# A gather and attention stage on one core: quads of tiles with nine row gathers, twelve slots, and own rows weighed on ScalarE

## The chip, the cores and the metric

The program runs on one core of a Trainium2 chip. The metric is the device time of one execution, in microseconds (us). Lower is better. The engines are called as in the profile: PE is TensorE's matmul, PEld its weight load, DVE is VectorE, ACT is ScalarE, POOL is GpSimd, SP is SyncE.

## What is computed

The reference takes 8192 nodes with 256 features and a sparse 8192 x 8192 adjacency matrix of int32 (each entry is one with chance 0.000244, so a row has two neighbours on average). Two layers follow each other, each on a normalised and rectified input:

```python
h = jnp.maximum(_layernorm(x, axis=-1), 0.0)
x = x + _L0_gnn_ref(h, adj, w_self, w_neigh)     # relu(h @ w_self.T + (adj @ h[:, 0]) * sum(w_neigh))
h = jnp.maximum(_layernorm(x, axis=-1), 0.0)
x = x + _L1_gnn_ref(h, adj, W, a_l, a_r)
...
mask = A + jnp.eye(n, dtype=A.dtype) > 0
Wh = (H @ W).reshape(n, N_HEADS, D_K)
e = jax.nn.leaky_relu(sl[:, :, None] + sr.T[None, :, :], negative_slope=NEG_SLOPE)
e = jnp.where(mask[:, None, :], e, -jnp.inf)
alpha = jnp.nan_to_num(jax.nn.softmax(e, axis=2), nan=0.0)
out = jnp.einsum('nhm,mhd->nhd', alpha, Wh).reshape(n, OUT_DIM)
return jax.nn.elu(out)
```

The second layer is an attention over each node's neighbours and itself, with four heads of 64 columns.

## The kernel before, in words

The kernel has two large stages. The **fill stage** streams the adjacency matrix (256 MB) once, in 64 tiles of 128 rows. TensorE packs each tile's ones, VectorE finds up to 16 neighbours of a row and sorts them into keys, and the first layer's result and the row table (264 columns: 256 of `H @ W`, four right scores, four left scores) are made and written to DRAM behind the stream. The first neighbour of a row is its "direct" neighbour. All further neighbours of a tile's rows are "extras": they are packed one after the other into lists of 128 places, two lists to a tile (`CHUNKS = 2`). A pair of tiles shares one list, so a pair has three (`EDGES`). The map from rows to places is kept as 0/1 matrices in `maps_all`.

The **attend stage** works on 32 pairs of tiles. Its functions are lists of instructions for one pair, and `run_pairs` writes them out for each engine in the order of a table of (function, lag): at step s the engine does function f for pair s minus its lag. Each engine runs its own list strictly in order, and the engines meet only at semaphores. Of one pair:

- SP brings its own rows (`own_rows`) into `G[..., 0, :]`, POOL gathers by `indirect_dma_start` one direct row for each of both tiles into `G[..., 1, :]` and the three lists into `E`: five gathers (`gather`, L939).
- DVE places the right scores of the listed rows (`place`, L1048), PE scatters them to the rows (`scatter`, L957), DVE adds, masks, takes the leaky ReLU and the maximum (`score_extra` L1057, `mask` L1063, `leaky` L1067, `highest` L1071, `shift` L1075), ACT takes the exponential (`exps`, L1014).
- DVE sums and inverts (`sum_exps` L1079, `invert` L1083) and multiplies into weights (`weights`, two instructions, L1087 and L1089). PE spreads the weights of the extras to the places of the lists (`spread`, L970), DVE selects and collapses them (`select` L1102, `collapse` L1106).
- DVE weighs the own and the direct rows (`weigh_direct`, L1097, 1024 elements to a partition) and the listed rows (`weigh_extra`, L1112, 768 elements). PE sums both in PSUM: `mix_direct` (L982, two matmuls with the identity, 512 columns each) and then `mix_edges` (L989, four matmuls of 256 columns).
- ACT takes the part below zero of the ELU (`elu_low`, L1023 and L1025, into SBUF), DVE adds X (`add_x`, L1121) and subtracts it (`take_low`, L1128), and SP writes the pair.

The tables of order before are `(scatter, 0), (spread, 1), (mix_direct, 1), (mix_edges, 1)` on PE, `(list_rows, 0), (unfold_maps, 2), (elu_low, 4), (exps, 2)` on ACT, and on DVE the one that the diff shows. G, E and the maps have four buffers (`RING2 = 4`): the gathers of pair t wait for the mix of pair t - 4. The fp32 matmuls leave two records each in the trace.

If a pair's lists overflow, or a row has more neighbours than slots, a separate slow path redoes the whole tile.

## Time and profile before

| | |
|---|---|
| median of three runs | 976.91 us (970.14 to 978.44) |
| span of the profiled execution | 966.0 us, which leaves 10.9 us of the median around the span |
| fill stage, to the last packed block | about 0 to 706 us |
| its drain, to the first gather of the attend stage | 706 to 735 us |
| attend stage | 735 to 966 us |
| engines in the attend stage, 840 to 865 us | DVE 24.2, PE 21.9, POOL 19.2, ACT 10.6 us busy of 25 |

Of the profiled execution only the span is printed, so its own time is taken as the median, which ends as the span does plus 10.9 us. An instruction's duration runs from its start to its last write. The next instruction of the same engine often starts earlier, so the distance from start to start is what an instruction costs its engine, and the end is what another engine waits for.

### The profile page before, as it was taken

To read this page: it belongs to the slowest core of one execution; us is meant where nothing else is said; L and a number is where in the kernel's file an instruction comes from. 1 tells how busy PE (TensorE), PEld (TensorE's weight loads), DVE (VectorE), ACT (ScalarE), POOL (GpSimd) and SP (SyncE) were. 2 spreads that over 40 slices of the span, in tenths; PEclk is the share of its full clock that TensorE was granted. 3 is DMA by queue.
4 is the path that set the end of the run, shared out by engine and by line. 5 is a ranking of instruction groups with operands and counts; after the bars stand their busy time and mean duration, and the time that the engine had idled before them with its cause. 6 is when DMAs were issued, how large, how long until landed. Compare 5 with 4: busy or idle time off the path is not lost.

```text
span 966.0 us, 14091 instructions
## 1 busy us (share of the span) xinstructions
PE 721.0 (75%) x3473; PEld 464.1 (48%) x3474; DVE 728.1 (75%) x2968; ACT 344.3 (36%) x1225; POOL 361.2 (37%) x430
## 2 busy tenths in 40 slices
PE   1268878767877787777788687777872888888886
PEld 1024545444544554454455454445551656655654
DVE  6666777766777677677667677766763899999997
ACT  1022343333334334334333333433343334433442
POOL 0023233223223223322322232233234777777770
PEclk9988998998989899999879999898986899999999
DMA  9999999999999999999999999999703466666552
GB/s 296 408 424 419 418 421 425 420 423 423 418 423 423 421 421 423 420 402 414 423 399 418 416 401 417 398 423 407 310 21 107 122 172 161 167 166 171 162 162 67
DMA packets 68467, 321.98 MB, mean 333 GB/s; under 512 B 13743, under 2 KB 47628, under 8 KB 52000
## 3 DMA queue, kind: packets, MB, share of 16 engines
q1 hardware_dynamic: 44160, 293.88, 74.9%
q0 software_dynamic: 13824, 17.44, 7.7%
q10 hardware_dynamic: 10400, 9.74, 3.1%
q8 instruction: 30, 0.49, 0.2%
q14 instruction: 53, 0.43, 0.1%
HBM read 308.25 MB, written 17.07 MB: 337 GB/s over the span
## 4 chain that ended last, share of the span: by engine, by line
DMA 60%; DVE 18%; PE 12%; issue 6%; SPq 2%; ACT 1%; POOL 0%; ACTq 0%; POOLq 0%; DVEq 0%
DMA big<-in_adj_dram 59%; PE p_pack L694 9%; DVE big L1112 3%; DVE big L1128 2%; SPq L252 2%; DVE big L1121 2%; DVE p_cnt L1106 1%; DVE big L1079 1%; DMA x_rows<-in_x_dram 1%; ACT big L1014 1%; DVE big L1071 1%; DVE big L1075 1%; DVE big L1102 1%; DVE big L1063 1%; DVE big L1087 1%
## 5 line engine op out<-in xcount | busy, mean ns | idle before, releaser
L694 PE MATMUL p_pack<-big,pack_w 128*128 128x512 fp8e5 x1024 | 291.7, 433 | 148.0 <-DMA big<-in_adj_dram 136.0
L305 POOL DMA_INDIRECT h0g<-h_table,nbr x192 | 192.1, 1001 | 473.8 <-ACT nbr L542 371.0
L694 PEld LDWEIGHTS p_pack<-big,pack_w 128*128 128x128 fp8e5 x1024 | 100.5, 104 | 288.1 <-issue 201.9
L939 POOL DMA_INDIRECT big<-row_table,lists x160 | 159.6, 998 | 63.2 <-issue 40.2
L376 DVE MAX8 tops<-p_pack 128x8 f32<-128x256 f32 x128 | 48.9, 423 | 129.7 <-PE p_pack L694 129.5
L510 ACT ACTIVATE nbr<-keys 128x1 uint32<-128x1 f32 x64 | 13.0, 203 | 350.6 <-DVE keys L411 350.6
L657 PE MATMUL p_u<-wselfT,big 128*128 128x256 f32 x256 | 70.9, 402 | 0.0
L681 PE MATMUL p_row<-w_gat_and_heads,big 128*128 128x264 f32 x256 | 68.1, 389 | 0.6 <-ACT rows L586 0.6
L570 ACT ACTIVATE big<-x_rows,nm,rs 128x256 f32<-128x256 f32 x64 | 38.4, 600 | 62.1 <-DVE nm L482 61.6
L989 PE MATMUL p_u<-big 128*128 128x256 f32 x192 | 48.0, 393 | 14.0 <-DVE big L1112 14.0
L1014 ACT ACTIVATE big<-big 128x136 f32<-128x136 f32 x32 | 10.1, 316 | 132.6 <-DVE big L1075 132.6
L630 PEld LDWEIGHTS p_u<-beyond,mapT 128*128 128x128 f32 x256 | 47.7, 235 | 20.1 <-issue 8.0
L989 PEld LDWEIGHTS p_u<-big 128*128 128x128 f32 x192 | 34.9, 191 | 37.9 <-DVE big L1112 33.6
L380 DVE FIND_INDEX8 found<-tops,p_pack 128x8 uint32<-128x256 f32 x128 | 52.6, 423 | 0.0
L957 PE MATMUL p_hT<-big 128*128 128x60 f32 x256 | 36.0, 286 | 20.5 <-DVE big L1048 16.1
L657 PEld LDWEIGHTS p_u<-wselfT,big 128*128 128x128 f32 x256 | 48.6, 211 | 4.5
L982 PE MATMUL p_u<-big,ident 128*128 128x512 f32 x96 | 48.4, 628 | 0.0
L957 PEld LDWEIGHTS p_hT<-big 128*128 128x128 f32 x256 | 32.7, 199 | 31.8 <-DVE big L1048 16.7
L681 PEld LDWEIGHTS p_row<-w_gat_and_heads,big 128*128 128x128 f32 x256 | 44.0, 192 | 5.2 <-issue 0.9
L630 PE MATMUL p_u<-beyond,mapT 128*128 128x16 f32 x256 | 40.4, 273 | 2.8 <-DVE mapT L456 2.7
L662 PEld LDWEIGHTS p_u<-h0g,map 128*128 128x128 f32 x256 | 39.1, 193 | 3.4
L1097 DVE TENSOR_TENSOR big<-big,p_pack 128x1024 f32<-128x1024 f32 x32 | 39.1, 1221 | 1.1
(152 smaller groups left out, 1396.5 us busy)
## 6 DMA issues: line engine op xcount, KB each, us to landing
big<-in_adj_dram SPq DMA_DIRECT2D x128, 2048.0 KB, 18.2
row_table<-rows ACTq DMA_DIRECT2D x64, 132.0 KB, 9.5
big<-row_table SPq DMA_DIRECT2D x32, 264.0 KB, 2.9
x_rows<-in_x_dram SPq DMA_DIRECT2D x8, 1024.0 KB, 12.9
out_dram<-big SPq DMA_DIRECT2D x32, 256.0 KB, 2.7
h0g<-h_table,nbr POOLq DMA_INDIRECT x192, 6.2
big<-row_table,lists POOLq DMA_INDIRECT x160, 3.0
big<-in_L_gnn_w_self_dram ACTq DMA_DIRECT2D x1, 256.0 KB, 5.1
```

The source lines that it names most:

```text
L305: nc.gpsimd.indirect_dma_start(out=h0g[r][:, j:j + 1], out_offset=None, in_=h0_dram[:, :], in_offset=bass.IndirectOffsetOnAxis(ap=nbr[r][: ...
L376: nc.vector.max(tops[r][:, 8 * half:8 * half + 8], p_pack[:, half * WIN:(half + 1) * WIN]).then_inc(search_step, 1)
L380: last = nc.vector.max_index(found[r][:, 8 * half:8 * half + 8], tops[r][:, 8 * half:8 * half + 8], p_pack[:, half * WIN:(half + 1) * WIN])
L630: last = nc.tensor.matmul(p_edge[:, c * SLOTS:(c + 1) * SLOTS], mapT[t % 2][:, c * P:(c + 1) * P], beyond[r][:], start=True, stop=True)
L657: nc.tensor.matmul(p_first[:, 0:D], hT[t % 2][:, c * P:(c + 1) * P], wselfT[:, c, :], start=(c == 0), stop=(c == DC - 1))
L662: last = nc.tensor.matmul(p_first[:, D:D + 1], map_[r][:, c * P:(c + 1) * P], h0g[r][:, DIRECT + c:DIRECT + c + 1], start=(c == 0), stop=( ...
L681: last = nc.tensor.matmul(p_row[:, 0:ROW], gT[t % 2][:, c * P:(c + 1) * P], wx[:, c, :], start=(c == 0), stop=(c == DC - 1))
L694: last = nc.tensor.matmul(p_pack[:], pack_w[:, block_no, :], low_bytes(n % HALVES)[:, i, :], start=(block_no == 0), stop=(block_no == BLOC ...
L939: nc.gpsimd.indirect_dma_start(out=dst, out_offset=None, in_=row_dram[:, :], in_offset=bass.IndirectOffsetOnAxis(ap=lists[r][:, n:n + 1], ...
L957: last = nc.tensor.matmul(of_pair(p_ext)[:, a], edges_to_rows(r, a, c), placed_sr[r][:, a + c], start=(c == 0), stop=(c == CHUNKS - 1))
L982: nc.tensor.matmul(both, ident[:], G[r][:, :, j, 0:D], start=(j == 0), stop=False)
L989: last = nc.tensor.matmul(both[:, a], edges_to_rows(r, a, c), E[r][:, a + c, 0:D], start=False, stop=(a == 1 and c == CHUNKS - 1))
```

## The change

The change touches the bookkeeping of the lists, the slots and the order of the attend stage.

- **Quads.** Four tiles now share five lists instead of two times three. The order in which the tiles are filled is 0, 1, 3, 2 of each quad (`tile_of`); the inner tiles' places begin behind the outer ones' (one more small matmul and a wider instruction in `first_places` and `map_extras`). The first pair of a quad gathers two direct rows and three lists, the second two direct rows and two lists: nine gathers for two pairs. `E` is a ring of three quads, `placed_sr` of two. Since a list is still needed by the second pair, the first pair's weighed rows go to a buffer of their own, `W`.
- **Slots.** 16 are still found, 12 are kept: `EXTRA` goes from 15 to 11 and `CAND` from 17 to 13, so the score instructions have 104, 88 or 132 elements for 136, 120 or 180.
- **Weights.** One DVE instruction over all 13 candidates in place of two.
- **Own and direct rows.** `weigh_direct` (one DVE instruction, 1024 elements) goes. ACT scales the own rows in eight copies of 64 columns with a scale read per partition (`weigh_own`), and DVE adds the weighed direct rows in eight instructions of 64 columns with a scalar read per partition (`sum_direct`), at the end of its step. PE's `mix_direct` is then one matmul of 512 columns in place of two, and it comes behind `mix_edges`.
- **ELU.** The second ELU instruction writes PSUM (`p_pack`), and `take_low` reads it there.
- **Order.** ACT has `elu_low` with lag 5, `weigh_own` with lag 3, and `unfold_maps` one step earlier (lag 1).

```diff
-SLOTS = 16
+FOUND = 16
+SLOTS = 12
...
-        E = [of_big(EDGES, ROW) for _ in range(RING2)]
+        E = [of_big(QUAD_LISTS, ROW) for _ in range(RINGE)]
+        W = of_big(EDGES, D)
...
+                for a in range(2):
+                    ask(r, a, G[r][:, a, 1, :])
+                for n, m in enumerate(range(QUAD_LISTS)[new_lists(r)]):
+                    ask(r, 2 * DIRECT + n, E_of(k, r)[:, m, :])
...
-            def mix_direct(k, r):
-
+            def mix_edges(k, r):
                 t = pair_no(k, r)
-                pe.wait_ge(direct_weighed, t + 1)
+                pe.wait_ge(weighed, t + 1)
...
+            def mix_direct(k, r):
+
+                pe.wait_ge(direct_weighed, pair_no(k, r) + 1)
+                both = p_mix[r][:].rearrange("p (a d) -> p a d", a=2)
+                nc.tensor.matmul(both, ident[:], G[r][:, :, 1, 0:D], start=False, stop=True).then_inc(mixed, 1)
+            run_pairs(pe, (scatter, 0), (spread, 1), (mix_edges, 1), (mix_direct, 1))
...
+            def weigh_own(k, r):
+                act.wait_ge(mix_step, (pair_no(k, r) + 1) * MIX)
+                for a in range(2):
+                    for h in range(HEADS):
+                        of_head = slice(h * DK, (h + 1) * DK)
+                        last = nc.scalar.activation(G[r][:, a, 0, of_head], G[r][:, a, 0, of_head], ACT.Copy,
+                                                    scale=pr[r][:, a, 0, h:h + 1])
+                last.then_inc(own_weighed, 1)
+            run_pairs(act, (list_rows, 0), (elu_low, 5), (weigh_own, 3), (unfold_maps, 1), (exps, 2))
...
+                nc.vector.tensor_tensor(pr[r], pr[r], heads(rden[r], CAND), ALU.mult).then_inc(mix_step, 1)
+
+            def sum_direct(k, r):
+                t = pair_no(k, r)
+                dve.wait_ge(own_weighed, t + 1)
+                for a in range(2):
+                    for h in range(HEADS):
+                        of_head = slice(h * DK, (h + 1) * DK)
+                        last = nc.vector.scalar_tensor_tensor(G[r][:, a, 1, of_head], G[r][:, a, 1, of_head],
+                                                              pr[r][:, a, 1, h:h + 1], G[r][:, a, 0, of_head],
+                                                              ALU.mult, ALU.add)
+                last.then_inc(direct_weighed, 1)
...
-            run_pairs(dve, (place, 0), (sum_exps, 1), (score_direct, 0), (invert, 1), (add_x, 3), (weights, 1), (weigh_direct, 1),
+            run_pairs(dve, (place, 0), (sum_exps, 1), (score_direct, 0), (invert, 1), (add_x, 3), (weights, 1),
                 (take_low, 3), (score_extra, 0), (select, 1), (mask, 0), (collapse, 1), (leaky, 0),
-                (weigh_extra, 1), (highest, 0), (shift, 0))
+                (weigh_extra, 1), (highest, 0), (shift, 0), (sum_direct, 1))
```

On DVE, in the steady part of the attend stage of the kernel before, this stands in a row (from `add_x` of pair s - 3 to `highest` of pair s):

```order
L1121 SCALAR_TENSOR_TENSOR big<-p_u,x_rows 128x512
L1087 TENSOR_TENSOR big<-big 128x2x60
L1089 TENSOR_TENSOR p_pack<-big 128x16
L1097 TENSOR_TENSOR big<-big,p_pack 128x4x256
L1128 TENSOR_TENSOR big<-big 128x512
L1057 TENSOR_TENSOR big<-p_hT,big 128x2x60
L1102 TENSOR_TENSOR big<-p_gT,onehot_all 128x180
L1063 TENSOR_TENSOR big<-big 128x136
L1106 TENSOR_REDUCE p_cnt<-big 128x12
L1067 SCALAR_TENSOR_TENSOR big<-big 128x136
L1112 TENSOR_TENSOR big<-big,p_cnt 128x3x256
L1071 TENSOR_REDUCE big<-big 128x8
```

In the changed kernel the same part reads, from `add_x` (L1197) to `weigh_extra` (L1187), `highest`, `shift` (L1146) and `sum_direct` (L1166):

```order
L1197 SCALAR_TENSOR_TENSOR big<-p_u,x_rows 128x512
L1158 TENSOR_TENSOR big<-big 128x104
L1204 TENSOR_TENSOR big<-big,p_pack 128x512
L1128 TENSOR_TENSOR big<-p_hT,big 128x2x44
L1174 TENSOR_TENSOR big<-p_gT,onehot_all 128x132
L1134 TENSOR_TENSOR big<-big 128x104
L1178 TENSOR_REDUCE p_cnt<-big 128x12
L1138 SCALAR_TENSOR_TENSOR big<-big 128x104
L1187 TENSOR_TENSOR big<-big,p_cnt 128x3x256
L1142 TENSOR_REDUCE big<-big 128x8
L1146 TENSOR_TENSOR big<-big 128x104
L1166 SCALAR_TENSOR_TENSOR big<-big 128x64 x7
```

The instruction of 1024 elements between the weights and `take_low` is gone, and eight of 64 elements stand behind `shift` (the first of them is a row of its own in the order, with the wait).

On PE, for the same pair, the matmuls with the identity stood between `spread` (L970) and `mix_edges` (L989) before:

```order
L957 MATMUL p_hT<-big 128x60 x4
L970 MATMUL p_gT<-big 128x60 x4
L982 MATMUL p_row<-big,ident 128x512 x2
L989 MATMUL p_row<-big 128x256 x4
L957 MATMUL p_hT<-big 128x60 x4
```

Now one matmul with the identity (L1049) stands between `mix_edges` (L1042) and the next pair's `scatter` (L1017); `spread` is L1030:

```order
L1017 MATMUL p_hT<-big 128x44 x4
L1030 MATMUL p_gT<-big 128x44 x4
L1042 MATMUL p_row<-big 128x256 x4
L1049 MATMUL p_row<-big,ident 128x512
L1017 MATMUL p_hT<-big 128x44 x4
```

It moved from a place where it had two engines' work beside it to the end of the pair's chain.

## Rows read from the trace of the kernel before

**Rows 1.** The page, busy tenths and granted clock in 40 slices of 24.15 us.

```profile
PEclk9988998998989899999879999898986899999999
DMA  9999999999999999999999999999703466666552
```

**Rows 2.** Stretches: busy us (and instructions) of each engine, granted clock, DMA share, GB/s.

```profile
50.00:700.00 650.00, 500.53 (x2442) 314.17 (x2443) 468.62 (x2217) 237.68 (x970) 191.05 (x245) 0.90 1.00 413
740.00:765.00 25.00, 16.43 (x64) 12.24 (x64) 13.83 (x42) 5.30 (x14) 19.11 (x20) 0.65 0.37 96
840.00:865.00 25.00, 21.89 (x111) 15.18 (x110) 24.23 (x65) 10.57 (x24) 19.21 (x20) 1.00 0.62 168
```

**Rows 3.** Timeline of POOL: start, duration, what, idle before it; first and last of 160.

```profile
735.25 1.00 POOL L939 DMA_INDIRECT big<-row_table,lists  x1 [14.74 <-ACT lists L1002]
...
942.37 0.99 POOL L939 DMA_INDIRECT big<-row_table,lists  x1 [0.30 <-issue]
```

**Rows 4.** Timeline of DVE over one pair's step.

```profile
861.34 0.34 DVE L1048 TENSOR_TENSOR big<-onehot_all,big 128x180 f32<-128x180 f32 x1
861.80 0.40 DVE L1079 TENSOR_REDUCE big<-big 128x8 f32<-128x136 f32 x1
...
863.14 0.17 DVE L1089 TENSOR_TENSOR p_pack<-big 128x16 f32<-128x16 f32 x1
863.34 1.22 DVE L1097 TENSOR_TENSOR big<-big,p_pack 128x1024 f32<-128x1024 f32 x1
864.48 0.68 DVE L1128 TENSOR_TENSOR big<-big 128x512 f32<-128x512 f32 x1
...
865.27 0.33 DVE L1102 TENSOR_TENSOR big<-p_gT,onehot_all 128x180 f32<-128x180 f32 x1
...
866.35 0.94 DVE L1112 TENSOR_TENSOR big<-big,p_cnt 128x768 f32<-128x768 f32 x1
867.22 0.38 DVE L1071 TENSOR_REDUCE big<-big 128x8 f32<-128x136 f32 x1
867.63 0.30 DVE L1075 TENSOR_TENSOR big<-big 128x136 f32<-128x136 f32 x1
867.85 0.34 DVE L1048 TENSOR_TENSOR big<-onehot_all,big 128x180 f32<-128x180 f32 x1
```

**Rows 5.** Timeline of ACT in the same step.

```profile
861.45 0.32 ACT L1014 ACTIVATE big<-big 128x136 f32<-128x136 f32 x1 [3.84 <-DVE big L1075]
...
861.86 1.03 ACT L1010 CAST big<-maps_all 128x1024 f32<-128x1024 uint8 x1
```

**Rows 6.** Timeline of PE in the same step (x counts records, two to a matmul).

```profile
860.83 1.99 PE L989 MATMUL p_u<-big 128*128 128x256 f32 x8 [0.63 <-DVE big L1112]
862.99 1.07 PE L957 MATMUL p_hT<-big 128*128 128x60 f32 x8 [0.16 <-issue]
863.90 1.06 PE L970 MATMUL p_gT<-big 128*128 128x60 f32 x8
864.79 1.94 PE L982 MATMUL p_u<-big,ident 128*128 128x512 f32 x4
```

**Rows 7.** Groups of PE, 765 to 955 us: busy us, mean ns of one record.

```profile
L989 PE MATMUL p_u<-big 128*128 128x256 f32 x177 | 44.2, 392 | 13.7 <-DVE big L1112 13.7
L982 PE MATMUL p_u<-big,ident 128*128 128x512 f32 x88 | 42.7, 608 | 0.0
```

**Rows 8.** Groups of DVE in the fill stage, 50 to 700 us; L456 has a scalar per partition.

```profile
L456 DVE SCALAR_TENSOR_TENSOR mapT<-places_row,above,from_first 128x256 f32<-128x256 f32 x62 | 30.0, 484 | 2.2
...
L470 DVE SCALAR_TENSOR_TENSOR x_rows<-big,x_rows 128x256 f32<-128x256 f32 x59 | 25.0, 425 | 2.0
```

**Rows 9.** Timeline of ACT in the fill stage; L550 has scale and bias per partition.

```profile
298.92 0.59 ACT L550 ACTIVATE big<-x_rows,nmr,rstd 128x256 f32<-128x256 f32 x1
299.41 0.35 ACT L559 COPY big<-p_hT 128x256 f32<-128x256 f32 x1
299.66 0.37 ACT L578 COPY big<-p_gT 128x256 f32<-128x256 f32 x1
```

**Rows 10.** Timeline: the scatter of the second pair, early in the attend stage.

```profile
750.20 1.96 PE L957 MATMUL p_hT<-big 128*128 128x60 f32 x8 [4.42 <-DVE big L1048]
```

More of the change, by code:

```diff
@@ L397, in sort @@
                 wait_alone(dve, searched, t + 1)
[L398 removed]
+                first, second = bits[r][:, 0:FOUND], bits[r][:, FOUND:PAIR]
                 step(nc.vector.tensor_scalar(first, tops[r][:].bitcast(I32), EXP_MASK, None, ALU.bitwise_and), 1)
@@ L513, in list_neighbours @@
                     wait_alone(act, spread_ready, t - RING + 1)
-                nc.scalar.activation(beyond[r][:, 0:EXTRA], keys[r][:, SORTED + DIRECT:KEYS], ACT.Copy, bias=-NOWHERE
+                nc.scalar.activation(beyond[r][:, 0:EXTRA], keys[r][:, SORTED + DIRECT:KEPT], ACT.Copy, bias=-NOWHERE
                                      ).then_inc(beyond_ready, 1)
@@ L770, in vector_redo_dense_sums @@
-            step(nc.vector.tensor_scalar(listed2, listed, 0.5, None, ALU.is_gt), 5)
-            step(nc.vector.tensor_reduce(dense_sum[:], listed2, AX.X, ALU.add), 6)
-            step(nc.vector.tensor_copy(dense_count[:], dense_sum[:]), 7)
+            step(nc.vector.tensor_copy(counted, p_cnt[0:1, TILES:2 * TILES]), 2)
+            counts = counted.rearrange("p (q s) -> p q s", s=QUAD)
+            outer, within = counts[:, :, 0:QUAD:QUAD - 1], counts[:, :, 1:QUAD - 1]
+            over = listed[:, 0:PAIRS].rearrange("p (q b) -> p q b", b=2)
@@ new lines, in vector_redo_dense_sums @@
+            wide = listed2[:, 0:PAIRS].rearrange("p (q b) -> p q b", b=2)
+            step(nc.vector.scalar_tensor_tensor(over, outer, float(P), within, ALU.max, ALU.add), 3)
+            step(nc.vector.tensor_scalar(over, over, -float(CHUNKS * P), 0.0, ALU.add, ALU.max), 4)
+            step(nc.vector.tensor_scalar(wide, outer, CHUNKS * P + 0.5, NOWHERE, ALU.is_gt, ALU.mult), 5)
+            step(nc.vector.tensor_tensor(over, over, wide, ALU.add), 6)
+            step(nc.vector.tensor_reduce(spilled[:, 0:QUADS], over, AX.X, ALU.add), 7)
@@ L980, in mix_direct @@
                 both = p_mix[r][:].rearrange("p (a d) -> p a d", a=2)
-                for j in range(ROWS):
-                    nc.tensor.matmul(both, ident[:], G[r][:, :, j, 0:D], start=(j == 0), stop=False)
-            def mix_edges(k, r):
-                pe.wait_ge(weighed, pair_no(k, r) + 1)
-                both = p_mix[r][:].rearrange("p (a d) -> p a d", a=2)
                 for a in range(2):
                     for c in range(CHUNKS):
-                        last = nc.tensor.matmul(both[:, a], edges_to_rows(r, a, c), E[r][:, a + c, 0:D], start=False,
-                                                stop=(a == 1 and c == CHUNKS - 1))
-                last.then_inc(mixed, 1)
-            run_pairs(pe, (scatter, 0), (spread, 1), (mix_direct, 1), (mix_edges, 1))
+                        nc.tensor.matmul(both[:, a], edges_to_rows(r, a, c), weighed_rows(k, r)[:, a + c],
+                                         start=(a == 0 and c == 0), stop=False)
+            def mix_direct(k, r):
[3 more added lines that the diff above has]
+            run_pairs(pe, (scatter, 0), (spread, 1), (mix_edges, 1), (mix_direct, 1))
         def scalar_attend_tiles(act):
@@ L1001, in list_rows @@
                                      ).then_inc(lists_ready, 1)
-                nc.scalar.activation(lists[r][:, 2:2 + EDGES], extra_ids[:, t, :], ACT.Copy, bias=NOWHERE
+                nc.scalar.activation(lists[r][:, 2:2 + new_count(r)], extra_ids[:, quad_no(k, r), new_lists(r)], ACT.Copy, bias=NOWHERE
                                      ).then_inc(lists_ready, 1)
```

233 lines of the change are left out of this document (130 added, 103 removed).

## The prediction

> **What bounds the kernel now.** I read the slices of the page first. Until slice 28 the DMA engines are full [rows 1], the fill stage moves 413 GB/s at a DMA share of 1.00 [rows 2], and the change neither takes a byte from that stream nor adds one. Whatever DVE, PE and ACT do there (four elements fewer in some small instructions, one more small matmul for every second tile) lies beside the stream. What is open is the attend stage, 735 to 966 us. There the stretches show DVE busy 24.23 of 25 us, POOL 19.21, PE 21.89 [rows 2].
>
> Two things are at their limit at once. POOL issues 160 gathers from 735.25 to 942.37, one each 1.303 us without a rest, so five cost 6.51 us a pair [rows 3]. DVE's step, from place to place, is also 6.51 us (861.34 to 867.85), and no row of DVE is idle for a gather [rows 4]. PE is behind both: its mix of edges waits 0.6 us for DVE's `weigh_extra`, and its scatter starts only at 862.99, behind ACT's unfolding of the maps, which ends at 862.89 [rows 5, 6].
>
> So I price three cadences after the change: POOL's, DVE's own sum, and the loop through PE and DVE. The longest sets the step.
>
> **POOL.** Nine gathers for two pairs are 9 x 1.303 / 2 = 5.86 us a pair. If POOL alone counted, 31 steps would give back 31 x 0.65 = 20 us.
>
> **DVE's own sum.** The distance from start to start is 0.87 us for 768 elements and 1.14 for 1024 [rows 4]: 1.05 ns an element and about 0.06 us fixed. From 6.51 us:
> - `weigh_direct` goes: -1.14.
> - The second weights instruction goes: from 863.14 to 863.34, -0.20.
> - Fewer slots: place 70 elements fewer on average, select and collapse 48 each, weights 16, six others (sum, score, mask, leaky, highest, shift) 32 each: 374 elements, -0.39.
> - `sum_exps` started 0.46 us behind place, which needs 0.25: it waited for the exponential, which ACT started only at 861.45 behind `shift` [rows 4, 5]. Now `sum_direct` stands between them: -0.21.
> - `sum_direct`, eight instructions of 64 elements. Each is 0.07 for the elements and 0.06 fixed, and the trace has no instruction of this size with a scalar per partition. The nearest is L456: 484 ns against 425 for the same shape with an immediate [rows 8], so such a scalar costs 0.06 us. Between 0.13 (the scalar's read hidden) and 0.25 (twice that cost) I take 0.19: +1.52.
>
> Together 6.51 - 1.14 - 0.20 - 0.39 - 0.21 + 1.52 = 6.09 us.
>
> **ScalarE's copies.** L550, with two operands per partition, keeps ACT for 0.49 us, the copy of the same 256 columns behind it for 0.25 [rows 9]: 0.12 for each operand. A copy of 64 columns with one comes to some 0.25 us, eight to 2.0 us, between 1.2 (no extra cost) and 3.0. ACT begins when the weights are done, 1.5 us into the step, and `sum_direct` comes 3 us after that at the earliest. ACT is busy 10.6 of 25 us [rows 2], 2.7 a pair, so 4.7 of 6.9 fits. I cost it at nothing; its cover is DVE's step, and at 3.0 it would just be reached. The Trainium skill (ScalarE: Activation LUTs, What ACT_TABLE_LOAD costs) says that each per-partition operand adds about 93 ns and that ACTIVATEs in a row overlap by about 93 ns; by that the eight take about 1.9 us, and the sum would not change.
>
> **The loop.** PE runs scatter(s+1), spread(s), mix_edges(s), mix_direct(s) in order. DVE's `select` needs the spread, `weigh_extra` needs `select`, mix_edges needs `weigh_extra`, and mix_direct needs `sum_direct`, the last thing in DVE's step. Scatter and spread of the next step are queued behind mix_direct. Before, DVE had 3.9 us of its own work ahead of `select` (place to L1102: 861.34 to 865.27 [rows 4]) and the spread was done at 864.96, 0.3 us earlier [rows 6]. After, only some 2.2 us are ahead of it, since `weigh_direct` and a weights instruction are gone. Pieces, from the spread's end to the next one's:
> - to DVE, 0.05 (the exponential ends at 861.77 and DVE starts on it at 861.80 [rows 4, 5]; between PE and DVE I allow a little more).
> - select to `weigh_extra`: 865.27 to 866.35 is 1.08 [rows 4], less 160 elements, 0.91.
> - `weigh_extra` 0.87, `highest` and `shift` 0.63 less 0.06 [rows 4], eight times 0.19, and 0.08 for the last one's end beyond its distance: 3.04.
> - to PE 0.05, and mix_direct. A pass of 512 columns follows the last by (1.94 - 0.61) / 3 = 0.44 [rows 6, 7]; two passes: 0.88.
> - scatter until spread can start, 863.90 to 864.79: 0.89 [rows 6]. The columns fall from 60 to 44, but the weight loads set this pace; none taken off. Spread 1.06.
>
> With the 0.05 at the start, the sum is 0.05 + 0.91 + 3.04 + 0.05 + 0.88 + 0.89 + 1.06 = 6.88 us. The other way round the loop, through the edges, replaces 3.04 + 0.05 by `weigh_extra` 0.94, 0.05 and eight passes of (1.99 - 0.39) / 7 = 0.23 [rows 6, 7], 1.83: 6.61 us. So 6.88 sets the step. DVE then waits about 0.8 us at `select`, for the spread. The scatter's own old wait goes (the maps are unfolded a step earlier), but mix_direct is late next in its place. Against 6.51 that is +0.37 us, and 31 steps give +11.5 us.
>
> **The ends.** The first pair needs five gathers as before. The second needs four, so its place comes 1.3 us earlier. But PE starts the stage at a granted clock of 0.65 on average over 740 to 765 us [rows 2], and at the lower level (1.2 GHz) the scatter takes 1.96 instead of 1.07 us [rows 6, 10]. In the loop scatter, spread and mix_direct stand in series, 2.8 us at full speed, so one or two slow steps lose 2 us more than before. The two about cancel. `take_low` reading PSUM, the three more steps on the list of dense tiles (they run while the last rows are still written) and the drain are within 0.5 us: nothing. Forecast: 976.9 + 11.5 = 988.4; I say 988.
>
> **Rivals.**
> - *The edges' way sets the loop* (small DVE instructions at 0.16 or less). Then `sum_direct` is not late, the step is 6.5 to 6.6 us, and the time 976 to 980: no difference. For it: PE would be nearly back to back. Against it: L456. The Trainium skill (Vector Engine (DVE) Microarchitecture Reference, 5.2 Measured stream behaviour on trn2) gives about 1.04 ns a column and 75 ns an instruction in a row; by that alone, with nothing for the scalar, the eight take 1.14 us and this rival wins. Rows 8 speak against leaving the scalar out.
> - *The clock falls.* Before, PE was idle for at most 0.6 us at a time and the clock was 1.00 in steady state; in the fill stage, where it is idle for longer stretches, the mean is 0.90 [rows 2, 6]. After the change PE will sit idle for 1.9 us in each pair, from the spread's end to `weigh_extra`'s. At a mean of 0.90, the 4.6 us of PE's work in the loop become 5.1, +0.5 us a step, another 15 us: 995 to 1005.
> - *Faster: DVE's own sum decides.* If PE's groups overlap better than I add them, so that the spread comes before DVE asks for it, the step is DVE's 6.09 (above POOL's 5.86): 31 x -0.42 = -13, 964 us. It decides once the loop is under 6.1, which the passes in rows 6 deny by 0.5 us.
> - *It doesn't do what it says.* Five lists must hold four tiles' extras. Counting the reference's adjacency for seed 0, the shared middle list needs at most 112 of 128 places and no row has over 9 neighbours, so no tile is redone; otherwise it would cost tens of us or more.
>
> **How the numbers follow.** The forecast's case 0.52 (983 to 993), the edges' way 0.22, the clock 0.17, faster 0.07, redone tiles 0.02. The two unknown prices put the forecast's own case at 980 (0.165 us each) to 1002 (0.25). The range leaves out the faster case and the far end of the clock's: 974 to 1001. A difference of 1%, 10 us, is about what a measurement of this kernel can tell from none. Over 1% slower (986.7 or more) are the clock, most of the forecast's case and redone tiles: 0.58. Within 1%: the edges' way and the near end of the forecast's case: 0.34. Faster: 0.08.
>
> **What would show it.** In the profile after: POOL with 144 gathers and rests between pairs; DVE's step 6.8 to 6.9 us with an idle time of about 0.8 before `select`, released by PE's spread; PE idle 1.9 us before mix_edges and mix_direct starting right behind `sum_direct`; ACT's eight copies done 1 us before DVE asks. I am wrong if the eight small instructions are 0.13 apart, if `select` does not wait, or if the clock in the stage is below 1.

## The result, and the profile after

The changed kernel takes 986.7 us, median of four executions (985.49 to 987.42), against 973.52 for the kernel before in the same comparison (969.72 to 978.44). The ratio is 1.0141, 95% interval 1.0098 to 1.0184: slower, by 1.4%. The span of the profiled execution is 985.7 us, and that execution took 987.42, so 1.7 us lie around a span. For the kernel before I had put 10.9 us there. Its profiled execution (966.0 us of span, so about 967.7) was quicker than all four of these. In the spans, which is how the steps are compared here, the change costs 19.7 us, and in the medians 13.2. The medians probably understate it: two of the four executions before took 977 and 978 us, while the 42 that ran later beside the experiments have medians of 969.6 to 969.9. Against those, which are from later runs, the changed kernel is 17 us, or 1.7%, slower.

The page of the changed kernel, granted clock and DMA share in 40 slices of 24.64 us:

```profile
PEclk9998999998989989899989989899975999999898
DMA  9999999999999999999999999999224555655551
```

Beside [rows 1] the fill stage looks as before. The clock dips once at the start of the attend stage, as before, and again in slices 38 and 40. The stretches (busy us and instructions of PE, PEld, DVE, ACT, POOL; granted clock; DMA share; GB/s) answer to [rows 2]:

```profile
740.00:765.00 25.00, 13.11 (x50) 10.93 (x50) 9.71 (x39) 6.86 (x24) 17.59 (x19) 0.56 0.40 111
865.00:890.00 25.00, 17.10 (x96) 13.04 (x94) 22.19 (x82) 16.50 (x51) 16.11 (x17) 1.00 0.58 163
915.00:940.00 25.00, 17.94 (x84) 13.63 (x82) 19.63 (x74) 15.40 (x48) 16.10 (x17) 0.86 0.56 153
963.20:985.70 22.50, 12.55 (x47) 8.14 (x46) 13.89 (x44) 7.69 (x23) 0.00 (x0) 0.81 0.14 48
```

In the steady part PE is busy 17.1 of 25 us where it was 21.9, DVE 22.2 where it was 24.2, POOL 16.1 where it was 19.2. None is at its limit: what sets the step is a loop through PE and DVE. One step of the timeline of the changed kernel (start, duration, what, idle before), beside [rows 3 to 6]:

```profile
869.28 1.00 POOL L989 DMA_INDIRECT big<-row_table,lists  x1 [0.30 <-issue]
...
869.44 1.99 PE L1042 MATMUL p_u<-big 128*128 128x256 f32 x8 [1.90 <-DVE big L1187]
...
869.85 1.65 DVE L1166 SCALAR_TENSOR_TENSOR big<-big 128x64 f32<-128x64 f32 x8
...
871.41 0.29 DVE L1119 TENSOR_TENSOR big<-onehot_all,big 128x132 f32<-128x132 f32 x1
...
871.55 1.12 PE L1049 MATMUL p_u<-big,ident 128*128 128x512 f32 x2
...
872.51 0.98 PE L1017 MATMUL p_hT<-big 128*128 128x44 f32 x8
...
873.34 2.02 ACT L1092 ACTIVATE big<-big 128x64 f32<-128x64 f32 x8 [1.79 <-DVE big L1158]
873.36 1.09 PE L1030 MATMUL p_gT<-big 128*128 128x44 f32 x8
873.53 1.00 POOL L989 DMA_INDIRECT big<-row_table,lists  x1 [1.95 <-PE p_u L1049]
...
874.49 0.30 DVE L1174 TENSOR_TENSOR big<-p_gT,onehot_all 128x132 f32<-128x132 f32 x1 [0.42 <-PE p_gT L1030]
...
875.34 0.95 DVE L1187 TENSOR_TENSOR big<-big,p_cnt 128x768 f32<-128x768 f32 x1
...
876.35 1.99 PE L1042 MATMUL p_u<-big 128*128 128x256 f32 x8 [1.90 <-DVE big L1187]
...
878.32 0.25 DVE L1119 TENSOR_TENSOR big<-onehot_all,big 128x88 f32<-128x88 f32 x1
```

The step from place to place is 6.91 us here, and 6.85 in nearly all others (after the fourth, two are 6.91). Follow the loop: `sum_direct` ends at 871.50, mix_direct (L1049) starts at 871.55, scatter behind it, spread ends at 874.45, DVE's `select` (L1174) has waited for it and starts at 874.49, and so on to the next `sum_direct` (876.76). POOL rests for 1.95 us before 873.53, since it waits for the mix (L1049) that frees its buffers.

At the start of the stage, at two places near its end and in the drain, matmuls of the same loop run at half clock. PE's timeline of the changed kernel (one step at the start, the mix of edges at the second of the two late places, and the last one in the drain):

```profile
750.31 1.93 PE L1017 MATMUL p_hT<-big 128*128 128x44 f32 x8 [3.45 <-DVE big L1119]
752.03 1.92 PE L1030 MATMUL p_gT<-big 128*128 128x44 f32 x8
755.85 3.78 PE L1042 MATMUL p_u<-big 128*128 128x256 f32 x8 [1.90 <-DVE big L1187]
759.42 1.91 PE L1049 MATMUL p_u<-big,ident 128*128 128x512 f32 x2
...
925.65 3.68 PE L1042 MATMUL p_u<-big 128*128 128x256 f32 x8 [1.90 <-DVE big L1187]
...
974.32 3.78 PE L1042 MATMUL p_row<-big 128*128 128x256 f32 x8 [1.81 <-DVE big L1187]
```

L1042 takes 1.99 us at the 2.4 GHz level and 3.7 to 3.8 at 1.2 GHz, each time here after PE had waited 1.8 to 1.9 us for `weigh_extra`. At the half level the mix is 1.7 us longer and the way round the loop through the edges becomes the longer one: mix_direct (759.42) starts straight behind the mix of edges, without a wait for `sum_direct`.

Where the 19.7 us of span are, from the starts of the 32 place instructions in both traces:

| stretch | before | after | difference |
|---|---|---|---|
| span's start to the first place | 743.4 | 744.6 | +1.2 |
| four first steps | 26.7 | 30.8 | +4.1 |
| other 27 steps | 175.8 (6.51 each) | 187.8 (6.85, two of 8.2) | +12.0 |
| last place to the end | 20.0 | 22.5 | +2.5 |

The rounded rows add up to 19.8. The first one need not be the change's: in b_mix_last below, whose fill stage is the kernel before's, the first place starts at 745.2, and in the kernels with the changed fill stage between 743.9 and 747.3.

### The profile page after: what moved, and what is told of

Read it like the earlier page. It is cut to its first block, busy times and chain, and to the rows that moved or that the text cites. A ratio compares the mean times of both kernels' runs of the same rounds, so it can differ in the third digit from the quotient of the medians.

```text
span 985.7 us, 14561 instructions
## 1 busy us (share of the span) xinstructions
PE 703.5 (71%) x3473; PEld 467.6 (47%) x3474; DVE 722.0 (73%) x3164; ACT 403.8 (41%) x1481; POOL 345.6 (35%) x417
## 4 chain that ended last, share of the span: by engine, by line
DMA 59%; PE 22%; DVE 14%; issue 2%; SPq 2%; ACT 0%; POOL 0%; ACTq 0%; POOLq 0%; DVEq 0%
DMA big<-in_adj_dram 57%; PE p_pack L717 9%; DVE big L1166 5%; PE p_gT L1030 3%; DVE big L1187 3%; PE p_hT L1017 3%; PE p_u L1049 3%; SPq L266 2%; DMA x_rows<-in_x_dram 1%; PE p_u L1042 1%; PE p_row L1049 1%; DVE big L1174 1%; DVE big L1142 1%; DVE big L1138 1%; DVE p_cnt L1178 1%
## 5 line engine op out<-in xcount | busy, mean ns | idle before, releaser
L989 POOL DMA_INDIRECT big<-row_table,lists x144 | 144.1, 1001 | 91.8 <-issue 46.0
L1042 PE MATMUL p_u<-big 128*128 128x256 f32 x192 | 53.0, 424 | 45.6 <-DVE big L1187 45.6
L1092 ACT ACTIVATE big<-big 128x64 f32<-128x64 f32 x256 | 64.6, 334 | 46.7 <-DVE big L1158 46.7
L1042 PEld LDWEIGHTS p_u<-big 128*128 128x128 f32 x192 | 37.7, 207 | 53.4 <-DVE big L1187 48.5
L1166 DVE SCALAR_TENSOR_TENSOR big<-big 128x64 f32<-128x64 f32 x256 | 52.8, 278 | 0.0
L1017 PEld LDWEIGHTS p_hT<-big 128*128 128x128 f32 x256 | 36.2, 205 | 31.2 <-DVE big L1119 15.7
L1017 PE MATMUL p_hT<-big 128*128 128x44 f32 x256 | 34.2, 288 | 14.8 <-DVE big L1119 14.8
L653 PE MATMUL p_u<-beyond,mapT 128*128 128x12 f32 x256 | 39.9, 268 | 2.6 <-DVE mapT L476 2.6
L570 ACT ACTIVATE big<-x_rows,nmr,rstd 128x256 f32<-128x256 f32 x64 | 37.7, 588 | 0.0
```

Of the source, the lines that this page charges most:

```text
L653: last = nc.tensor.matmul(p_edge[:, c * SLOTS:(c + 1) * SLOTS], mapT[t % 2][:, c * P:(c + 1) * P], beyond[r][:], start=True, stop=True)
L989: nc.gpsimd.indirect_dma_start(out=dst, out_offset=None, in_=row_dram[:, :], in_offset=bass.IndirectOffsetOnAxis(ap=lists[r][:, n:n + 1], ...
L1017: last = nc.tensor.matmul(of_pair(p_ext)[:, a], edges_to_rows(r, a, c), placed_sr[quad_no(k, r) % RINGQ][:, 2 * second(r) + a + c], start= ...
L1042: nc.tensor.matmul(both[:, a], edges_to_rows(r, a, c), weighed_rows(k, r)[:, a + c], start=(a == 0 and c == 0), stop=False)
L1092: last = nc.scalar.activation(G[r][:, a, 0, of_head], G[r][:, a, 0, of_head], ACT.Copy, scale=pr[r][:, a, 0, h:h + 1])
L1166: last = nc.vector.scalar_tensor_tensor(G[r][:, a, 1, of_head], G[r][:, a, 1, of_head], pr[r][:, a, 1, h:h + 1], G[r][:, a, 0, of_head], A ...
```

## The experiments

The kernel before was run beside every group: 969.84, 969.6, 969.75 and 969.87 us, medians of 7, 7, 17 and 11 executions. The changed kernel itself was not run again beside them, and experiments given with one execution have no interval. Where the changed kernel is compared with an experiment, its own 986.7 us or its span of 985.7 is meant. "Step" is from one place instruction to the next.

### Is it the place of mix_direct in the loop?

**b_mix_last** is the kernel before with only the order on PE changed. The wait on `added` and the start of the accumulation move with it.

```diff
-            run_pairs(pe, (scatter, 0), (spread, 1), (mix_direct, 1), (mix_edges, 1))
+            run_pairs(pe, (scatter, 0), (spread, 1), (mix_edges, 1), (mix_direct, 1))
```

> The kernel before, with one thing moved: on TensorE the two matmuls with the identity (mix_direct) come behind the matmuls over the lists (mix_edges) instead of ahead of them; the work is the same. Theory (the place at the end of the pair's chain is what costs): scatter and spread of the next pair are queued behind two more matmuls, the loop from one spread's end to the next is 0.05 + 1.08 + 0.94 + 0.05 + 1.83 + 1.76 + 0.89 + 1.06 = 7.7 us, so the step goes from 6.51 to about 7.7 us and the time up by about 36 us. Rival (TensorE has slack, and what costs in the changed kernel is VectorE's eight small instructions or ScalarE's copies): the step stays at 6.5 us.

It took 1031.86 us (one execution, span 1030.1). PE's timeline:

```profile
866.67 1.99 PE L991 MATMUL p_u<-big 128*128 128x256 f32 x8 [2.10 <-DVE big L1113]
868.50 1.88 PE L980 MATMUL p_u<-big,ident 128*128 128x512 f32 x4
...
874.21 2.65 PE L991 MATMUL p_u<-big 128*128 128x256 f32 x8 [2.10 <-DVE big L1113]
876.65 2.96 PE L980 MATMUL p_u<-big,ident 128*128 128x512 f32 x4
...
883.43 1.78 PE L991 MATMUL p_row<-big 128*128 128x256 f32 x7 [2.10 <-DVE big L1113]
```

From 866.67 to 874.21 the step is 7.54 us at full clock, against 6.51, where the theory had 7.7. PE now idles 2.10 us before the mix of edges where it idled 0.6 [rows 6], with no other edit. The next step is 9.22, since in it the clock fell (L991 takes 2.65, L980 2.96). So the loop is shown. The time rose by 62 us where 36 were expected: 31 x 1.03 = 32 are the loop, and most of the rest is the lower clock. Thirteen steps of 9.2 us and more take 24 us above 7.54, and the drain, with mixes at half clock, is 9 us longer than before.

### Is it the eight small instructions, and does the tenth gather matter?

**a_imm** takes the scalar per partition out of `sum_direct`. The direct rows are then weighed by the constant 0.5 and not by their weights.

```diff
-                                                              pr[r][:, a, 1, h:h + 1], G[r][:, a, 0, of_head],
+                                                              0.5, G[r][:, a, 0, of_head],
```

> The changed kernel, with an immediate 0.5 in place of the scalar per partition in the eight small VectorE instructions (sum_direct); so the direct rows are weighed by a constant and not by their attention weight. Theory: the scalar's read costs 0.06 us each, the distance of two falls from 0.195 to 0.13 us, eight give 0.5 us; TensorE's mix_direct is then released by its own mix_edges and the step is set by the other way round the loop, 6.5 to 6.6 us for 6.85, 8 to 10 us less in all. Rival (the read is hidden, the instruction's own fixed cost is 0.13 us): distance and step stay at 0.195 and 6.85 us.

**a_ten** has POOL issue a tenth gather for two pairs, into a spare tile that nothing reads.

```diff
+                if second(r):
+                    ask(r, 1, spare[r // 2][:])
```

> The changed kernel with a tenth gather for two pairs: the second pair of a quad gathers its second direct row once more, into a spare tile, and waits for it, so the gathers are again 160. Theory (GpSimd is not what the changed kernel waits for): the step stays at 6.85 us, GpSimd's own need is 6.51 us, and the time stays within 2 us of 986.7. Rival (the saved gather shortens the step and something else costs more): the step and the time grow by up to 0.65 us a pair, 10 to 20 us in all.

a_ten took 989.4 us (one execution, span 987.6), with a step of 6.85 and two of 8.2 as in the changed kernel. Its POOL timeline, five gathers from 868.64 (the fifth into `spare`) to the next pair's first at 875.50, still has a rest of 0.65 us between pairs, where 0.30 is the usual distance:

```profile
868.64 1.00 POOL L991 DMA_INDIRECT big<-row_table,lists  x1 [0.65 <-issue]
...
873.85 1.00 POOL L991 DMA_INDIRECT spare<-row_table,lists  x1 [0.30 <-issue]
875.50 1.00 POOL L991 DMA_INDIRECT big<-row_table,lists  x1 [0.65 <-issue]
```

So the gather that the change saves is worth nothing in this loop. (The span is 1.9 us longer than the changed kernel's: the first place comes 1.3 us later, and the steps add up to 0.6 more, all of it at the start, where the first step has five gathers again and takes 6.50 us for 5.42.)

a_imm took 1011.74 us (one execution, span 1010.0), 25 more than the changed kernel, although its loop is shorter. DVE and PE in its timeline:

```profile
866.88 0.29 DVE L1119 TENSOR_TENSOR big<-onehot_all,big 128x132 f32<-128x132 f32 x1
...
875.13 1.17 DVE L1166 SCALAR_TENSOR_TENSOR big<-big 128x64 f32<-128x64 f32 x8
...
876.22 0.24 DVE L1119 TENSOR_TENSOR big<-onehot_all,big 128x88 f32<-128x88 f32 x1
```

```profile
865.38 3.78 PE L1042 MATMUL p_u<-big 128*128 128x256 f32 x8 [1.90 <-DVE big L1187]
...
874.72 3.62 PE L1042 MATMUL p_row<-big 128*128 128x256 f32 x8 [1.91 <-DVE big L1187]
...
882.82 1.99 PE L1042 MATMUL p_u<-big 128*128 128x256 f32 x8 [1.90 <-DVE big L1187]
```

The eight instructions now take (876.22 - 875.13) / 8 = 0.136 us each, against 0.195 in the changed kernel, where place follows 1.56 us behind their start. The scalar per partition costs 0.06. The steps cycle through 6.47, 9.34 and 8.09: in the first the clock holds, and 6.47 is the step that the theory had at 6.5 to 6.6; in the others it is low for the mixes, and its mean over 865 to 890 us is 0.77. The expected 8 to 10 us less did not come. A shorter loop with the same wait of 1.9 us lost the clock in two steps of three. To see what the clock is worth, it has to be held.

### What is the clock worth?

**a_fill** is the changed kernel with three matmuls of 256 columns (`keep_busy`) between spread and mix_edges, in PE's wait. They write a PSUM tile that is free at that time, and nothing reads them.

```diff
+            def keep_busy(k, r):
+                t = pair_no(k, r)
+                if t + 1 >= RING2:
+                    pe.wait_ge(added, t - 2)
+                for _ in range(3):
+                    nc.tensor.matmul(p_mix[(t + 1) % RING2][:, 0:2 * P], ident[:], X[:, 0, :], start=True, stop=True)
...
-            run_pairs(pe, (scatter, 0), (spread, 1), (mix_edges, 1), (mix_direct, 1))
+            run_pairs(pe, (scatter, 0), (spread, 1), (keep_busy, 1), (mix_edges, 1), (mix_direct, 1))
```

> The changed kernel with three matmuls of 256 columns that nobody reads, on TensorE between spread and mix_edges, where it sits idle for 1.9 us in every pair. Theory (an idle TensorE lets the granted clock fall, and a step at the lower clock is 1.3 us and more longer): the clock stays at 1.00 once it has risen, no step behind the first four is longer than 6.85 us, and the time falls by 2 to 5 us. Rival (the steps of 8.2 us come from something else, or the extra matmuls delay the chain): the long steps stay, or every step grows by up to 1.3 us and the time by up to 40.

It took 980.23 us (979.05 to 982.16), ratio to before 1.0117 (1.0100 to 1.0134). PE in the same step, and the stretch that answers to 915 to 940 above:

```profile
877.46 1.07 PE L1030 MATMUL p_gT<-big 128*128 128x44 f32 x8
878.35 1.54 PE L1039 MATMUL p_row<-x_rows,ident 128*128 128x256 f32 x6
880.42 1.99 PE L1049 MATMUL p_u<-big 128*128 128x256 f32 x8 [0.53 <-DVE big L1194]
```

```profile
915.00:940.00 25.00, 22.91 (x122) 17.26 (x121) 22.50 (x86) 16.28 (x52) 16.78 (x18) 1.00 0.55 151
```

The wait of 1.90 is filled to 0.53, the loop is not longer, the step is 6.84 to 6.92 everywhere after the second, and no half-clock rows stand between 757 and 975 us. The span is 977.7, 8.0 less than the changed kernel's: 3.8 in the first four steps, 2.5 in the others (the two late places), 2.6 in the drain (19.9 us now, as before the change), less 1.0 since the first place is later here. So all three terms that the forecast missed go away when PE is kept busy. With the clock up, the change costs 980.23 - 969.6 = 10.6 us in the medians, which is what 31 steps of 0.34 come to (10.5). In the spans it is 977.7 - 966.0 = 11.7, of which 2.1 are the later first place and 9.7 the steps.

**a_imm_fill** puts the same three matmuls into a_imm, again with the direct rows weighed by the constant.

> The changed kernel with the immediate 0.5 in place of the scalar per partition in sum_direct (the direct rows are weighed by a constant), and with the three unread matmuls between spread and mix_edges. Theory (the run with the immediate alone was longer only because the granted clock fell to 0.77; its undisturbed steps were 6.47 us): the clock stays at 1.00 and nearly every step is 6.47 us, so the time is 974 to 978 us, 10 us under the changed kernel and 35 under the run with the immediate alone. Rival (the lower clock has another reason than TensorE's idle time): the pattern 6.47, 9.35, 8.09 stays.

It took 967.45 us (one execution, span 965.7), 44 less than a_imm. (The 974 to 978 expected counted the shorter step and nearly nothing for the kept clock: a_fill's 980.23 less 31 x 0.38 is 968.) DVE's place instructions (L1126 here) are 6.47 apart in its timeline:

```profile
875.02 0.29 DVE L1126 TENSOR_TENSOR big<-onehot_all,big 128x132 f32<-128x132 f32 x1
...
881.49 0.25 DVE L1126 TENSOR_TENSOR big<-onehot_all,big 128x88 f32<-128x88 f32 x1
```

The two edits together bring the kernel back to the time before. In this order of the queues it is the scalar per partition, read eight times a step, that costs the 0.38 us between 6.85 and 6.47. It doesn't cost more because the way through the edges then sets the step: PE's mix_direct follows its own mix of edges without a wait.

### Can the sum be taken out of the loop?

**a_lag2** gives `sum_direct` and mix_direct one step more: DVE sums pair s - 2 ahead of `score_extra`, PE adds it between spread and mix_edges.

```diff
-            run_pairs(pe, (scatter, 0), (spread, 1), (mix_edges, 1), (mix_direct, 1))
+            run_pairs(pe, (scatter, 0), (spread, 1), (mix_direct, 2), (mix_edges, 1))
...
-                (take_low, 3), (score_extra, 0), (select, 1), (mask, 0), (collapse, 1), (leaky, 0),
-                (weigh_extra, 1), (highest, 0), (shift, 0), (sum_direct, 1))
+                (take_low, 3), (sum_direct, 2), (score_extra, 0), (select, 1), (mask, 0), (collapse, 1), (leaky, 0),
+                (weigh_extra, 1), (highest, 0), (shift, 0))
```

> The changed kernel with sum_direct and mix_direct one step later: VectorE adds the direct rows with lag 2, behind take_low and ahead of score_extra, and TensorE's matmul with the identity stands with lag 2 between spread and mix_edges. Theory (the step is the loop through sum_direct and mix_direct): that loop is gone, the loop through the edges is 0.05 + 0.91 + 0.94 + 0.05 + 1.83 + 0.89 + 1.06 = 5.7 us, below VectorE's own sum of 6.09 plus 0.2 for the exponential it waits for again. The step is 6.2 to 6.4 us, the wait at select is gone, and the time is 15 to 20 us under the changed kernel, 967 to 972 us: slightly below before. Rival (VectorE's small instructions cost what they cost wherever they stand): the step stays at 6.8 to 6.9 us.

It took 1010.9 us (1009.41 to 1012.59), ratio 1.0389 (1.0315 to 1.0463). The expectation of 967 to 972 us failed. Single steps are 6.03, even shorter than the 6.2 to 6.4 expected, but they alternate with steps of 9.2 to 10.6. The group of place, 765 to 955 us, tells one reason:

```profile
L1119 DVE TENSOR_TENSOR big<-onehot_all,big 128x132 f32<-128x132 f32 (+1 forms) x24 | 6.6, 275 | 31.2 <-DMA big<-row_table,lists 31.2
```

Place waits 31.2 us for gathers: they wait for the mix that frees their buffers, and that mix is one step later now. (The trace names ACT's `list_rows` as the releaser of most of them. But the lists that they need were written 7 us or more earlier, and in every second pair the first gather starts 0.85 to 0.88 us behind the end of the mix of four pairs before, as in nearly all pairs of the changed kernel.) And the clock falls (0.73 to 0.90 in stretches of 25 us). **a_lag2_fill** treats both: the lists, which need only the earlier mix, are gathered first and the direct rows last, and two unread matmuls fill PE.

```diff
+                if t >= 6:
+                    wait_alone(pool, mixed, t - 4)
+                for n, m in enumerate(range(QUAD_LISTS)[new_lists(r)]):
+                    ask(r, 2 * DIRECT + n, E_of(k, r)[:, m, :])
                 if later_pair(k):
                     wait_alone(pool, mixed, t - RING2 + 1)
                 for a in range(2):
                     ask(r, a, G[r][:, a, 1, :])
-                for n, m in enumerate(range(QUAD_LISTS)[new_lists(r)]):
-                    ask(r, 2 * DIRECT + n, E_of(k, r)[:, m, :])
```

> The kernel with sum_direct and mix_direct one step later, with two mends: two unread matmuls of 256 columns between mix_direct and mix_edges, and the gathers of the lists issued ahead of those of the direct rows, which alone wait for the late mix. Theory: the undisturbed step of 6.03 us (the one seen in every second step of the run without the mends) becomes the step of all pairs, the clock stays at 1.00, and the time falls from 1010.9 to 961 to 967 us, under before. Rival (every second step was long because of the gathers' buffers and not of the clock, and the mend of the gathers is not enough): steps alternate between 6.0 and 8 us or more.

It took 978.7 us (976.29 to 980.04), ratio 1.0090 (1.0071 to 1.0109): 32 us less than a_lag2, but 12 above the upper end of what I expected. Which of the two mends gave how much was not tried. Its steps are 6.55 and 7.1 for the 6.03 hoped for, for two reasons: small waits of DVE (0.19 for the exponential, 0.17 for `elu_low`), and the clock, which is still low in part of many steps. PE's timeline:

```profile
869.35 1.95 PE L1058 MATMUL p_u<-big,ident 128*128 128x512 f32 x2 [0.97 <-DVE big L1175]
871.10 1.91 PE L1041 MATMUL p_u<-x_rows,ident 128*128 128x256 f32 x4
```

**a_lag2_fill_warm** adds twelve unread matmuls of 512 columns between the fill stage's last matmul and the first scatter, to start the stage at full clock.

> As the run before (late sum_direct and mix_direct, two mends), and twelve unread matmuls of 512 columns on TensorE while it waits for the first gathers of the attend stage, so that the stage begins at the full clock. Theory: the first four steps take 5.4, 6.5, 6.1 and 6.1 us instead of 5.4, 7.8, 9.4 and 8.1 of the changed kernel, and the time is another 2 to 4 us lower, 958 to 964 us. Rival (the first steps wait for the gathers whatever the clock): no difference from the run before.

It took 979.48 us (976.99 to 980.65), ratio 1.0098 (1.0079 to 1.0116): nothing gained, where 958 to 964 had been expected. The stretches around the start show why:

```profile
744.00:751.00 7.00, 3.91 (x15) 1.92 (x13) 1.76 (x7) 0.48 (x3) 5.48 (x6) 0.98 0.36 99
751.00:761.00 10.00, 8.71 (x28) 7.15 (x29) 6.00 (x26) 4.77 (x18) 7.56 (x9) 0.50 0.35 95
```

The clock was up until 751 us, but PE had nothing to do until the second pair's rows came, and then ran at the lower level for ten microseconds all the same. The first two steps, 5.22 and 6.61 us, are about what four and five gathers at 1.303 take (5.21 and 6.52): the start waits for gathers.

### A version that beats both?

**a_best** is a_lag2_fill with other tables of order: `add_x` and `take_low` straight behind place on DVE, so that the exponential has time, and `unfold_maps` ahead of `elu_low` on ACT.

```diff
+            run_pairs(act, (list_rows, 0), (weigh_own, 3), (unfold_maps, 1), (elu_low, 4), (exps, 2))
...
+            run_pairs(dve, (place, 0), (add_x, 3), (take_low, 3), (sum_exps, 1), (score_direct, 0), (invert, 1), (weights, 1),
+                (sum_direct, 2), (score_extra, 0), (select, 1), (mask, 0), (collapse, 1), (leaky, 0),
+                (weigh_extra, 1), (highest, 0), (shift, 0))
```

> The kernel with the late sum_direct and mix_direct, the lists gathered first and two unread matmuls, and now two orders changed: on VectorE add_x and take_low stand between place and sum_exps, and on ScalarE elu_low is done before exps, behind unfold_maps. Theory (the step of 6.55 us before this mend is VectorE's own sum of 6.1 plus 0.2 of waiting for the exponential and 0.2 for elu_low, and the longer steps are the lower clock): the step is 6.1 to 6.2 us, the clock stays at 1.00 behind the start, and the time is 12 to 16 us under the run before it, 963 to 967 us, under the kernel before by 0.3 to 1%. Rival (VectorE's instructions need 6.5 us in any order, or gathers come late): steps stay at 6.5 us or alternate.

It took 968.54 us (965.39 to 970.46, 12 executions) against 969.75: ratio 0.9981 (0.9963 to 0.9999), hardly less than before and above the 963 to 967 expected. Most steps are 6.26 to 6.46 where 6.1 to 6.2 was expected, and some are 7.15, where the clock fell. **a_best_nofill** is the same without the two unread matmuls.

> The same kernel without the two unread matmuls. Theory (the clock falls when TensorE is idle for long): the order has left TensorE idle for about 1 us ahead of the matmuls over the lists and 0.5 us ahead of mix_direct, less than the 1.9 us of the changed kernel, so the clock may hold here too: then the steps are as with the unread matmuls and the time within 3 us of it. Rival (every kernel of this family loses its clock without the unread matmuls): long steps of 8 to 10 us come back and the time is 15 to 40 us higher.

It took 976.76 us (one execution, span 975.0), its steps mostly alternating between 6.26 and 7.30. So the unread matmuls are worth 8 us here; neither the 3 us of the theory nor the 15 to 40 of the rival.

**a_tt** drops the eight small instructions. One DVE instruction of 512 elements weighs the direct rows, and PE sums own and direct rows with two matmuls in place of one, pair s - 2. The rest is a_best_nofill.

```diff
-                for a in range(2):
-                    for h in range(HEADS):
-                        ...
+                nc.vector.tensor_tensor(rows_by_head, rows_by_head, w, ALU.mult).then_inc(direct_weighed, 1)
...
+                nc.tensor.matmul(both, ident[:], G[r][:, :, 0, 0:D], start=False, stop=False)
                 nc.tensor.matmul(both, ident[:], G[r][:, :, 1, 0:D], start=False, stop=True).then_inc(mixed, 1)
```

> The reordered kernel without unread matmuls, and without the eight small VectorE instructions: VectorE weighs the direct rows in one instruction of 512 elements, as the kernel before did for both kinds of rows, and TensorE sums own and direct rows in two matmuls with the identity (lag 2). ScalarE's eight copies stay. Theory (the eight instructions, 1.56 us a pair, are what the change paid on VectorE, and gathers are next): VectorE needs 6.3 - 1.56 + 0.60 = 5.3 us, TensorE 5.3, GpSimd 5.86, so the step is 5.9 to 6.0 us. TensorE has 0.9 us more real work in a shorter step, so the clock holds nearly always. The time is 953 to 960 us, 1 to 1.7% under the kernel before. Rival (the late mix leaves the gathers short of buffers, or the clock falls all the same): steps of 6.3 us and more, time 963 us or above.

It took 954.32 us (951.85 to 959.69, six executions) against 969.87: ratio 0.9835 (0.9798 to 0.9872). This is inside the 953 to 960 expected, and below both kernels. A stretch of its steady part, and rows of its timeline:

```profile
865.00:890.00 25.00, 24.30 (x124) 17.67 (x122) 22.85 (x70) 18.50 (x59) 18.59 (x19) 1.00 0.68 187
```

```profile
846.69 0.25 DVE L1123 TENSOR_TENSOR big<-onehot_all,big 128x88 f32<-128x88 f32 x1 [1.13 <-DMA big<-row_table,lists]
...
872.43 0.68 DVE L1169 TENSOR_TENSOR big<-big 128x512 f32<-128x512 f32 x1
...
873.48 1.10 PE L1052 MATMUL p_row<-big,ident 128*128 128x512 f32 x2
...
874.42 1.02 PE L1053 MATMUL p_row<-big,ident 128*128 128x512 f32 x2
```

The instruction L1169 takes 0.68 us where the eight took 1.65. PE has real work in its gap (24.3 of 25 us busy), waits for `weigh_extra` almost nowhere, and the clock is 1.00 from 759 to 950 us with no unread matmul. The steps are 5.8 to 6.1, and three of 7.1, two of them in the steady part, where place waits 1.13 us for the gathers. Most steps are now what POOL's nine gathers for two pairs come to, 5.86. How much of the 22 us against a_best_nofill is the shorter work of DVE and how much the clock was not separated.

## Why the prediction was right or wrong

The time, 986.7 against 988 forecast, is closer than the steps deserve, and that is luck. Two errors cancelled: the base was some 9 us too high (976.9 for an execution that took about 967.7), and the change was put some 8 us too low. The sum of the working was +11.5 us of span, the measured difference 19.7.

- **The loop and its step: right.** Forecast 6.88, measured 6.85. Its pieces are in the trace: PE idle for 1.90 before mix_edges (forecast 1.9), mix_direct 0.05 behind `sum_direct`'s end, `select` late by 0.42 to 0.65 (forecast about 0.8), the eight instructions 0.195 apart (forecast 0.19). b_mix_last shows that the place of the identity matmuls alone makes such a loop, and a_imm_fill that the eight instructions set its length (6.47 without their scalars). With the clock up, the whole change costs 10.6 us in the medians (a_fill); the sum said 11.5.
- **The price of the scalar per partition: right.** 0.06 us in rows 8, and 0.195 - 0.136 = 0.06 in a_imm. The Trainium skill's figures (Vector Engine (DVE) Microarchitecture Reference, 5.2 Measured stream behaviour on trn2), 1.04 ns a column and 75 ns an instruction, give an estimate of 0.142 for 64 columns: a_imm's 0.136 agrees, and the instruction that reads a scalar per partition stands outside it at 0.195.
- **ScalarE's copies: right.** Eight end 2.02 us after they begin (forecast 2.0), at 875.36, 1.4 us before `sum_direct` starts (forecast 1). One takes 334 ns; the Trainium skill (ScalarE: Activation LUTs, What ACT_TABLE_LOAD costs) gives an estimate of 332 for it, which agrees.
- **POOL no longer the bound: right.** 144 gathers, with rests of 1.95 us, as in the step shown, and 0.65 in turn. With a tenth gather the step stays (a_ten).
- **"The two about cancel" (the ends): wrong.** This is the step that failed. The first four steps cost 4.1 us where the constant step accounts for 4 x 0.34 = 1.4. I had priced one or two slow steps at 2 us and set against them the second pair's earlier gathers. The earlier gathers came (first step 5.42 against 6.38), but the next three steps, each with matmuls at half clock, took 7.84, 9.43 and 8.14 where the kernel before had 6.73, 7.16 and 6.46. I had left the drain at nothing, and it cost 2.5. It holds a mix at half clock (974.32).
- **The clock: held to be a rival, and partly true at the same time.** I made it an all-or-nothing case, with a mean of 0.90 through the stage and 15 us. It came in part: 1.00 from 790 to 915 us, two low steps behind it (+2.6), and the start and the drain above. a_fill shows that these terms, 8.0 us of span, are the clock. The price of the rival was not right either. It counted 4.6 us of PE's work, with the mix of edges in it, while the way that sets the step holds 2.8 (mix_direct, scatter and spread): at a mean of 0.90 that is 0.3 us a step and about 10 us in all. And the clock was not low by a tenth everywhere but half in single steps. There the way through the edges is the longer one: its forecast 6.61 and the 1.7 us by which the mix of edges is longer give an estimate of 8.3, and the late steps took 8.2. My statement "I am wrong if the clock in the stage is below 1" therefore came true for three stretches, though the step that I forecast stood.
- **The edges' way** and **DVE's own sum** as the bound: neither set the step at full clock, and `select` waits for the spread in the steps shown. The edges' way did set it in a_imm_fill, where the eight instructions are 0.136 apart as that rival asked: 6.47 us for its 6.5 to 6.6, and the time before (967.45), as it said.

What stays open: why the changed kernel loses the clock in two late steps only, while a_imm, with the same wait of 1.90 us in a shorter step, loses it in two steps of three; that filling the wait restores it is shown for both. The 1.2 us by which the first place comes later lies inside the spread of the runs (743.9 to 747.3), so it can't be put down to the change.

## What to carry to other kernels

Work that is moved to the end of an in-order queue is priced by the loop that it closes: write down who waits for whom from one step to the next, and add the durations round the loop. Here it gave the step to 0.03 us, while the sums of busy time said "faster". Such a loop leaves TensorE idle, and then the granted clock may fall, so it pays to give it real work in the gap. In a_tt, where a second matmul with the identity stands in place of eight small instructions, the clock held and the time fell below both kernels. Take the base for a sum from the profiled execution itself, not from the median.

## What the runs showed of the hardware that was not expected

- A shorter loop can be slower: a_imm takes 0.06 us off each of eight instructions and lost 25 us, since the granted clock fell to 0.77. Unread matmuls gave back 44 us there, 6.5 in a_fill, 8 in a_best.
- PE may be busy by its rows, and the clock still falls. In a_best (stretches of its trace):

```profile
862.40:865.90 3.50, 2.91 (x21) 2.54 (x20) 3.46 (x16) 2.00 (x9) 2.89 (x3) 1.00 0.75 229
865.90:869.30 3.40, 3.40 (x8) 2.09 (x7) 3.33 (x9) 2.55 (x7) 2.18 (x3) 0.51 0.51 112
```

  In the first stretch PE is busy 2.91 of 3.50 us, mostly with the 44-column matmuls of scatter and spread, and in the next the clock is 0.51. Its idle time there is 0.54 us before mix_direct, at 865.55. Which part of this costs the clock was not tried by itself.
